# Input rows normalised inside the first layer of a two-layer Mamba stack, two chunks ahead, with a new chunk timetable

## The edit

`norm_input` is gone. In the first layer, chunk G normalises the rows of chunk G+2: SyncE loads them into `x_gate`, ScalarE makes sums, squares, the inverse deviation (by `Ln` and `Exp`) and the scaling in 15 steps in given slots, GpSimd makes the bias, TensorE turns them (a new kind of tile, `norm`), and ScalarE stores them to `xt`. The input of the chunk's own gate is loaded into the same `x_gate` afterwards, at group 22 in place of 3. Chunks 0 and 1 are normalised ahead of and within the prologue. The order of the products, the slots in which their results are taken, GpSimd's sums and products and the skip and y tiles have new places in both layers.

```diff
-ORDER = [("conv_half", 0, 0), ("conv_half", 1, 0), ("delta", 4, 0), ("conv", 0, 0), ("conv_half", 2, 0), ("delta", 5, 0),
...
+ORDER = [('conv_half', 0, 0), ('conv_half', 1, 0), ('delta', 4, 0), ('conv', 0, 8), ('conv_half', 2, 0), ('delta',
+         5, 0), ('conv', 1, 0), ('conv_half', 3, 0), ('delta', 6, 0), ('conv', 2, 0), ('delta', 7, 0), ('conv_half',
+         4, 0), ('conv', 3, 0), ('conv_half', 5, 0), ('conv', 4, 0), ('conv_half', 6, 0), ('conv', 5, 0),
+         ('conv_half', 7, 0), ('conv', 6, 0), ('conv', 7, 0), ('norm', 0, 0), ('out', 0, 0), ('norm', 1, 8),
+         ('x_proj', 0, 0), ('norm', 2, 0), ('norm', 3, 0), ('turn_c', 0, 0), ('out', 1, 0), ('delta_next', 0, 0),
+         ('delta_next', 1, 0), ('out', 2, 0), ('delta_next', 2, 0), ('delta_next', 3, 4), ('out', 3, 0), ('gate', 0,
+         4), ('gate', 1, 0), ('gate', 2, 0), ('gate', 3, 0), ('gate', 4, 0), ('gate', 5, 0), ('gate', 6, 0),
+         ('gate', 7, 0)]
...
+TAKE_LATER = {('out', 0): -1, ('gate', 0): 1, ('gate', 2): 2, ('delta_next', 0): -1, ('conv', 5): -1, ('delta', 5): -1}
+SILU_LATER = (1, 2, 4, 3)
+V_SUM_AT = (11, 10, 11, 11, 11, 11, 11, 9, 9, 9, 11, 11, 11, 10, 11, 9)
+JOIN_AT = (41, 72)
-W_AT = {17: ("sum", 2), 21: ("product", 2), 25: ("sum", 3), 29: ("product", 3),
-        49: ("sum_next", 0), 53: ("product_next", 0), 57: ("sum_next", 1), 61: ("product_next", 1)}
+W_AT = {13: ('sum', 2), 19: ('product', 2), 25: ('sum', 3), 27: ('product', 3), 47: ('sum_next', 0), 51:
+        ('product_next', 0), 56: ('sum_next', 1), 63: ('product_next', 1)}
+NORM_SLOTS = (10, 11, 13, 14, 20, 22, 25, 27, 28, 30, 31, 51, 52, 53, 56)
+NORM_STEPS = [("sum", j) for j in range(J)] + [("mean", 0)] + [("square", j) for j in range(J)] + [("log", 0), ("rstd", 0)] + [
+              ("scale", j) for j in range(J)]
+BIAS_AT = 22
-Y_AT = ((116, 118, 120, 122), (22, 24, 26, 28))
-SKIP_AT = ((7, 4, 5, 6), (30, 33, 36, 39))
+Y_AT = ((116, 118, 120, 122), (22, 25, 27, 29))
+SKIP_AT = ((7, 4, 5, 8), (31, 33, 35, 38))
-WEIGHT = {"x_proj": 1.1, "delta": 1.25, "delta_next": 1.25, "turn_c": 0.5, "state": 0.55, "skip": 1.05, "y": 0.55}
+WEIGHT = {"x_proj": 1.1, "delta": 1.25, "delta_next": 1.25, "turn_c": 0.5, "norm": 0.5, "state": 0.55, "skip": 1.05, "y": 0.55}
...
 # SyncE
+                if k == 1 and kind.norms:
+                    if not kind.first:
+                        sp.wait_ge(proj_done, proj_base(G, kind) + C_PROJ)
+                    load_rows(G + NORM_AHEAD, PROLOGUE_NORMED)
-                if k == 3:
+                if k == (22 if kind.norms else 3):
                     sp.wait_ge(z_set, G * 2 + C_Z)
+                    if kind.norms:
+                        sp.wait_ge(proj_done, proj_base(G, kind) + (kind.place[LAST_NORM] + 1 + C_PROJ))
                     load_x(x_gate, G, kind.layer, xgate_in)
...
 # TensorE
+        def turn_rows(out, X, k):
+            if k == 0:
+                pe.wait_ge(rows_normed, X + 1)
+            for j in range(J):
+                mm = pe.transpose(out[:, j * P:(j + 1) * P], x_gate[:, j, k * P:(k + 1) * P], ident[:])
+            mm.then_inc(proj_full, 1)
...
 # ScalarE
+        def norm(X, what, j):
+            step = X * 11
+            if what == "sum":
+                if j == 0:
+                    act.wait_ge(rows_in, X * 16 + 16)
+                act.activation(x_gate[:, j, :], x_gate[:, j, :], ACT.Copy, accum_out=neg_mean[:, j:j + 1]).then_inc(norm_step, 1)
...
+            if what == "square":
...
+                act.activation(stage[:], x_gate[:, j, :], ACT.Square, bias=neg_mean[:, j:j + 1],
+                               accum_out=spread[:, j:j + 1]).then_inc(norm_step, 1)
...
+            if what == "scale":
+                if j == 0:
+                    act.wait_ge(norm_step, step + 11)
+                    act.wait_ge(bias_set, X + 1)
+                at = X * J + j
+                ins = act.activation(x_gate[:, j, :], x_gate[:, j, :], ACT.Identity, scale=rstd[:, at:at + 1], bias=nmr[:, at:at + 1])
...
+        def store_turned(src, X, k, freed):
+            out = x_conv[:, k, :] if X == 0 else conv_in[:, k % 2, 3:3 + T]
+            if X > 0 and k > 1:
+                act.wait_ge(xt_stored[k % 2], X * (KD // 2) * 16 + 16)
+            act.copy(out, src).then_inc(proj_done, 1)
+            act.wait_ge(proj_done, freed)
+            act.dma_start(d["xt"][X, :, k, :], out).then_inc(xt_stored[k % 2], 16)
...
+        for slot in NORM_AT:
+            norm(0, *NORM_AT[slot])
+        for k in range(KD):
+            store_turned(first_tile(n), 0, k, n + 1 + C_PROJ)
+            n += 1
+        late = list(NORM_AT.values())
         for b in range(0, NB, 2):
...
+            for what, j in late[(0, 5, 9, 11)[b // 2]:(5, 9, 11, 15)[b // 2]]:
+                norm(1, what, j)
+        for k in range(KD):
+            store_turned(first_tile(n), 1, k, n + 1 + C_PROJ)
+            n += 1
```

More of the change, by code:

```diff
@@ L35 @@
 RING = 2
-ORDER = [("conv_half", 0, 0), ("conv_half", 1, 0), ("delta", 4, 0), ("conv", 0, 0), ("conv_half", 2, 0), ("delta", 5, 0),
[L42 to L47, removed]
+ORDER = [('conv_half', 0, 0), ('conv_half', 1, 0), ('delta', 4, 0), ('conv', 0, 8), ('conv_half', 2, 0), ('delta',
[6 more added lines that the diff above has]
+         ('gate', 7, 0)]
+PRODUCTS = {"delta": 1, "conv_half": KD, "conv": TAPS, "out": NB, "x_proj": NB, "delta_next": 1, "turn_c": 1, "gate": KD, "norm": 1}
 SLOTS_BODY = GROUPS * HB
@@ L104, in timetable @@
         if kind == "conv":
-            earliest = end_of["conv_half", x] + CONV_LAG
+            earliest = max(earliest, end_of["conv_half", x] + CONV_LAG + TAKE_LATER.get(("conv_half", x), 0))
         if kind == "x_proj":
-            earliest = end_of["conv", NB - 1] + TAKE_LAG + 1
+            earliest = end_of["conv", NB - 1] + TAKE_LATER.get(("conv", NB - 1), 0) + TAKE_LAG + SILU_LATER[1] + 1
         if kind in ("turn_c", "delta_next"):
-            earliest = end_of["x_proj", 0] + XDBL_LAG
+            earliest = end_of["x_proj", 0] + XDBL_LAG + TAKE_LATER.get(("x_proj", 0), 0)
         slots = []
@@ L120, in timetable, with tiles @@
         end = end_of[kind, x] = slots[-1]
+        late = end + TAKE_LAG + TAKE_LATER.get((kind, x), 0)
         if kind == "conv_half":
-            take[end + TAKE_LAG - TAPS_LEAD].append(("taps", x, i))
-        take[end + TAKE_LAG].append((kind, x, i))
+            take[late - TAPS_LEAD].append(("taps", x, i))
+        take[late].append((kind, x, i))
         if kind.startswith("delta") and x % 2 == 1:
             for q, part in enumerate(("exp", "ln")):
-                take[end + TAKE_LAG + 1 + q].append((part + kind[5:], x // 2, i))
+                take[late + 1 + q].append((part + kind[5:], x // 2, i))
         if kind == "conv" and x % HB == HB - 1:
-            take[end + TAKE_LAG].append(("silu_u", x // HB, i))
+            take[late + SILU_LATER[x // HB]].append(("silu_u", x // HB, i))
         if kind == "gate" and x % HB == HB - 1:
-            take[end + TAKE_LAG].append(("silu_z", x // HB, i))
+            take[late + SILU_LATER[2 + x // HB]].append(("silu_z", x // HB, i))
     return work, take, end_of
 WORK, TAKE, END_OF = timetable()
-def tiles(first, last):
-    kept = [i for i, (kind, _, _) in enumerate(ORDER) if not (first and kind in NOT_FIRST or last and kind in NOT_LAST)]
+def tiles(first, last, norms):
+    kept = [i for i, (kind, _, _) in enumerate(ORDER)
+            if not (first and kind in NOT_FIRST or last and kind in NOT_LAST or kind == "norm" and not norms)]
     return {i: n for n, i in enumerate(kept)}, len(kept)
-PROJ_TILES, PROJ_FIRST = tiles(False, False)[1], tiles(True, False)[1]
-PROJ_PROLOGUE = 2 * NB + 1 + 1 + HB
+PROJ_PROLOGUE = 2 * NB + 1 + 1 + HB + NORM_AHEAD * KD
 V_AT = (0, 3)
 HALF_Q = STATES // 2
-SUM_LAG_Q = 11
 V_BUFFER = (0, 1, 2, 1, 2, 1, 2, 1, 2, 1, 0, 1, 0, 1, 0, 1)
@@ L217, with __init__ @@
 class Kind:
-    def __init__(self, layer, at_start=False, at_end=False, over=False):
+    def __init__(self, layer, at_start=False, at_end=False, over=False, norms=False):
         self.layer = layer
@@ L225, in __init__ @@
         self.layer_next = layer + self.leaves
-        self.place, self.n_tiles = tiles(self.first, self.last)
+        self.norms = norms
+        self.place, self.n_tiles = tiles(self.first, self.last, norms)
         self.turns = FIRST_TURNS if self.first else END_TURNS if over else ALL_TURNS
@@ L230, in has @@
     def has(self, what):
-        return not (self.first and what in NOT_FIRST or self.last and what in NOT_LAST)
+        return not (self.first and what in NOT_FIRST or self.last and what in NOT_LAST or what == "norm" and not self.norms)
 def all_chunks(eng, run):
@@ L238, in all_chunks @@
         start, end = layer * NC, layer * NC + NC - 1
-        run(start, Kind(layer, at_start=True))
+        run(start, Kind(layer, at_start=True, norms=layer == 0))
         for G in range(start + 1, end):
-            run(G, Kind(layer))
```

(119 more changed lines are left out.)

9 lines of the change are left out of this document (6 added, 3 removed).

## The computation

```python
def _mamba_block(x, W_in, w_c, b_c, W_x, W_dt, b_dt, A_log, Dp, W_out):   # D_INNER 1024, D_STATE 16, D_CONV 4
    xz = jnp.einsum('bld,ed->ble', x, W_in)
    xc, z = jnp.split(xz, 2, axis=-1)
    ...
    u = jax.nn.silu(xc).transpose(0, 2, 1)        # xc after a causal convolution of 4 taps, per channel
    x_dbl = jnp.einsum('bld,ed->ble', u, W_x)
    dt, Bm, Cm = jnp.split(x_dbl, [DT_RANK, DT_RANK + D_STATE], axis=-1)
    delta = jax.nn.softplus(jnp.einsum('blr,dr->bld', dt, W_dt) + b_dt)
    A = -jnp.exp(A_log)
    dA = jnp.exp(jnp.einsum('bld,dn->bldn', delta, A))
    dBu = jnp.einsum('bld,bln,bld->bldn', delta, Bm, u)
    ...                                           # h = dA_t * h + dBu_t along the sequence, y_t = sum_n h * C_t
    y = ys.transpose(1, 0, 2) + u * Dp
    y = y * jax.nn.silu(z)
    return jnp.einsum('bld,od->blo', y, W_out)

x = x + _layernorm(attn(_layernorm(x)))           # attn: two _mamba_blocks, then + its own input
x = x + _layernorm(ffn(_layernorm(x)))            # ffn: soft mixture of 16 experts
```

## Where the time went without the edit

| | us |
|---|---|
| median of 3 runs (lowest, highest) | 8282.85 (8280.65, 8285.81) |
| profiled execution, its own time | 8274.51 |
| its span | 8272.7 |
| VectorE (DVE) busy | 7510.0 (91%) |
| TensorE (PE) busy | 7286.1 (88%) |
| GpSimd (POOL) busy | 6706.9 (81%) |
| ScalarE (ACT) busy | 5880.2 (71%) |

### Its profile

How to read it: one execution, slowest core, us unless ns; L and a number is a source line. 1 busy time by engine, 2 the same in 40 slices (tenths; PEclk the granted TensorE clock), 3 DMA queues, 4 the chain that set the end, 5 groups by cost and what they waited for, 6 DMA issues and landing times. The chain is left out here.

```text
span 8272.7 us, 103474 instructions
## 1 busy us (share of the span) xinstructions
PE 7286.1 (88%) x31688; PEld 4150.8 (50%) x31688; DVE 7510.0 (91%) x8674; ACT 5880.2 (71%) x10830; POOL 6706.9 (81%) x2890
## 2 busy tenths in 40 slices
PE   5799999999999999998999999999999999877896
PEld 3455555545545555555554554555555555445753
DVE  2799999999999999999999999999999999986617
ACT  5777777777777777777777777777777777754415
POOL 0799999999999999998999999999999999971103
PEclk7899999999999999999999999999999999987789
DMA  5111111111111111121111111111111111115424
GB/s 194 56 47 52 53 53 53 54 54 54 54 49 53 54 54 47 51 65 62 64 53 54 53 54 48 54 53 52 48 52 52 54 54 54 48 37 183 184 97 152
DMA packets 223327, 550.39 MB, mean 67 GB/s; under 512 B 26273, under 2 KB 26529, under 8 KB 201825
## 3 DMA queue, kind: packets, MB, share of 16 engines
q1 hardware_dynamic: 196448, 459.30, 17.9%
q10 hardware_dynamic: 26368, 84.95, 2.6%
HBM read 442.44 MB, written 101.71 MB: 66 GB/s over the span
## 5 line engine op out<-in xcount | busy, mean ns | idle before, releaser
L951 POOL TENSOR_TENSOR bu<-w,b_rep 128x1024 f32<-128x1024 f32 x2048 | 4808.1, 2365 | 634.3 <-DVE h L1029 633.8
L1029 DVE TENSOR_TENSOR_SCAN h<-decay,h_last,bu 128x512 f32<-128x512 f32 x3840 | 4803.6, 1270 | 91.5 <-ACT decay L746 91.5
L746 ACT ACTIVATE decay<-delta,neg_a 128x512 f32<-128x512 f32 x4096 | 2790.2, 691 | 816.3 <-DVE h L1029 788.5
L537 PEld LDWEIGHTS turn<-ident_m,h 128*128 128x128 f32 x16384 | 1936.3, 142 | 2836.1 <-DVE acc L1049 1622.6
L537 PE MATMUL turn<-ident_m,h 128*128 128x128 f32 x16384 | 2569.9, 281 | 527.1 <-DVE acc L1049 498.9
L1049 DVE SCALAR_TENSOR_TENSOR acc<-turn,c_now,acc 128x512 f32<-128x512 f32 x3072 | 2234.4, 727 | 67.4 <-PE turn L537 67.2
L762 ACT ACTIVATE prod<-turn,c_now 128x512 f32<-128x512 f32 x1024 | 701.9, 685 | 547.5 <-PE turn L537 440.1
L966 POOL TENSOR_TENSOR prod<-prod 128x1024 f32<-128x1024 f32 x448 | 1056.9, 2359 | 8.7 <-ACT prod L762 8.7
L466 PE MATMUL proj<-conv_in,conv_diag 128*128 128x512 f32 x2048 | 1022.4, 595 | 18.5 <-ACT halo L680 18.5
L466 PE MATMUL proj<-x_conv,w_in 128*128 128x512 f32 x2048 | 1014.8, 594 | 18.1 <-DMA x_conv<-xt 17.9
L466 PE MATMUL proj<-zy,w_out 128*128 128x512 f32 x2048 | 1028.5, 604 | 0.9 <-DVE zy L1058 0.9
(11 more groups left out here) (170 smaller groups left out, 5844.4 us busy)
## 6 DMA issues: line engine op xcount, KB each, us to landing
b_rep<-b_rows SPq DMA_DIRECT2D x1024, 256.0 KB, 3.2
x_conv<-xt SPq DMA_DIRECT2D x32, 1024.0 KB, 7.0
x_gate<-xt SPq DMA_DIRECT2D x32, 1024.0 KB, 7.0
xt<-stage ACTq DMA_DIRECT2D x128, 256.0 KB, 2.4
x_n<-in_x_dram SPq DMA_DIRECT2D x16, 1024.0 KB, 5.6
xt<-xt_n ACTq DMA_DIRECT2D x16, 1024.0 KB, 4.1
x_l<-in_x_dram SPq DMA_DIRECT2D x16, 1024.0 KB, 6.4
mt_l<-xt SPq DMA_DIRECT2D x16, 1024.0 KB, 6.3
```

What stands on the lines that cost most here:

```text
L537: mm = pe.transpose(out[:, b * P:(b + 1) * P], h[:, (G * GROUPS + k) % H_RING, b, j * P:(j + 1) * P], ident[:])
L746: act.activation(decay[:, (G * SLOTS_BODY + s) % DEC_RING, :], delta[:, blk, :], ACT.Exp, scale=neg_a[:, n, blk:blk + 1]).then_inc(decay_s ...
L951: pool.tensor_tensor(bu[:, (G * PAIRS + s // 2) % BU_RING, :, :], w[:, blk:blk + 2, :], b_rep[:, g % B_RING, :].unsqueeze(1).to_broadcast( ...
L1029: dve.tensor_tensor_scan(h[:, (G * GROUPS + k) % H_RING, b, :], decay[:, (G * SLOTS_BODY + s) % DEC_RING, :], bu[:, (G * PAIRS + s // 2) % ...
```

## A guess before measuring

VectorE was taken to set the pace in the two layers. From 8282.85 us, 107 us off for the start and 14 us net in the layers (42 won, 28 lost) gave 8162 us, with 8110 to 8210 us holding it 8 times in 10.

## Measured

The edit saved 2.5% of the run time.

The kernel after takes 8071.3 us (median of 4 runs, 8069.74 to 8072.89) where the kernel before takes 8281.75 us (4 runs, 8276.62 to 8285.81): a ratio of 0.9746, 95% interval 0.9729 to 0.9763, or 210 us less. The profiled spans differ by 204.0 us, 8272.7 and 8068.7; the profiled execution of the kernel before, 8274.51 us, was 7 us shorter than its median.

The account below looks back on a forecast made before the run.

Parts of the forecast that it names:

- The direction: Whole kernel: faster with chance 0.95, same 0.02, slower 0.03.
- the account of the start: Ahead of the first scan: first product 121 us earlier, at about 25 us, less 14 us on the way, 107 us gained.
- the term for the new timetable: In all 32 chunks: wins back at most VectorE's 4.6 us lost in each; taken as 1.3 us each, 42 us.
- 14 us for chunk 1: Between first product and first scan: normalising chunk 1 adds 10 us of delayed round and 4 us for turned tiles.
- The 10 us for delayed convolution rounds: Between first product and first scan: chunk 1, normalised between the convolutions, delays the next round by an estimated 10 us.
- The cost of the rows in the layer: First layer, 14 chunks: added ScalarE and TensorE work makes VectorE lose 2 us more in each, 28 us.
- The rival that was feared: Rows land late, ScalarE and VectorE stand still 8 us in each of 14 chunks: 8288 us; slower given 0.03.

## Looking back

### Why the prediction was wrong, and what was right in it

The forecast was 8162 us (8110 to 8210); the kernel takes 8071.3 us, 210 us less than before, and below the range. The direction was right and the account of the start nearly so. The step that failed is the term for the new timetable: it was put at 1.3 us a chunk, 42 us in all, and it gave 3.0 us a chunk, 95.6 us. By itself this puts the time below the range: 8162 - 54 = 8108 us.

**The main cause in two parts.** About 117 us come from the stage that is gone, and most of the rest from the new order of TensorE's and ScalarE's work. The four combinations, timed (us):

| | old timetable | new timetable |
|---|---|---|
| rows normalised in a stage ahead | 8280.35 | 8182.59 |
| rows normalised inside the first layer | 8224.58 | 8071.3 |

The last was timed in another session than the first three, with the kernel before at 8281.75 us in place of 8280.35. The timetable alone, with the stage left in place, wins 98 us; with the rows inside it wins 153 us, since it also absorbs most of their cost. Moving the rows inside wins 111 us under the new timetable (by the traces 115.8 us at the start, less 7.7 us in the layer, and 1.9 us behind it), and only 56 us under the old. In that fourth kernel, rows inside under the old timetable, the four turned tiles of the rows were put in without room of their own, so its time holds for this placing and not for the best one that the old order allows.

**The start: right, 10 us too careful.** The forecast put the first product at about 25 us and allowed 14 us for chunk 1 on the way to the first scan, 107 us gained in all. The product started at 21.33 us and the way grew by 7.6 us: 117.1 us gained. How the 14 us were split was wrong. The 10 us for delayed convolution rounds didn't come: ScalarE did chunk 1's sums and squares between its other work, and TensorE paused once among those products, for 0.24 us. The scaling, the turning and the storing, put at 4 us, held up the silu by 8.7 us (ScalarE ended the convolutions at 77.75 us and began the silu's table load at 86.47 us; in the kernel before the load followed within 0.02 us). TensorE's products ahead of that took 1.8 us less than before and the projection of x behind it 0.7 us more.

**The cost of the rows in the layer: mis-sized.** The forecast allowed 2 us in each of 14 chunks, 28 us. It was 7.7 us (the first layer lasts 3541.5 us with rows, 3533.8 us with the same timetable and none), seen as one wait of 0.48 us for a turned tile. ScalarE is busy for 178.9 us of such a chunk against 169.2 us without rows, TensorE for 204.7 against 202.7 us. With the old timetable, and the tiles placed as said, the rows cost 71.5 us in the first layer, nearly all of it VectorE's waits for turned tiles, 67.7 us against 15.3 us in the same 2400 us; about 18 us of it, by my estimate, fell in chunks in which TensorE's clock went down.

**The timetable: the step that failed.** The forecast said that it could win back at most the 4.6 us that VectorE lost in a chunk (the rows it read give 36.4 us in 8.05 chunks, 4.5 us), and took 1.3 us in each of 32 chunks, 42 us, without a reason for that share. With the stage left in place the two layers together became 7171.1 - 7075.5 = 95.6 us shorter, 3.0 us a chunk, so the bound held and the share was too small. The rows of the trace of before held a better one: more than half of the 4.5 us was one wait of 2.48 us, in every chunk, behind a softplus and a silu that stood next to each other on ScalarE. A steady chunk went from 223.57 to 221.02 us. Of these 2.55 us, 4.53 - 2.32 = 2.2 us are waits, and the other 0.34 us are in VectorE's busy time, 219.12 against 218.78 us. The records of its instructions overlap by 0.08 us where one follows the other without a wait; three waits fewer give about 0.25 of the 0.34 us by this, an estimate. 32 x 2.55 is 82 us.

The remaining 14 us were out of the forecast's sight, which had read one window in the first layer. Nine chunks of the second layer lost 6.0 us, with an added wait of 1.49 us, and took 225.2 us in place of 223.6, and these are the chunks in which TensorE's granted clock was 0.5 for 3.4 us behind the projection of x. Under the new timetable no chunk in the middle of a layer is longer for its clock.

**None of the moves timed alone carries it.** With only that softplus and silu moved apart in the old kernel the time was the same (ratio 0.9993, 0.9984 to 1.0003): the 2.48 us wait fell to 1.13, but another rose from 0.30 to 1.08 us, and chunks with the low clock behind the projection of x came 19 times in place of 9; at full clock a chunk was 0.5 us shorter. With the skip tiles (u * Dp) moved as well it was 26 us less, and VectorE then waited 1.17 us for the copy of C. Put back alone in the new kernel, the softplus and the silu cost 45 us. With GpSimd's old places put back, and the stage left in place, the kernel took 8182.54 us against 8182.59 us: they are worth nothing that these runs can tell. That the gain sits in the timetable of TensorE and ScalarE is shown; how it divides among the other moves of those two engines isn't settled, and it wasn't tried further.

**How the miss of 91 us divides**: 54 us are the timetable, 20 us the rows in the layer and 10 us the start. The last 6 us or so lie between the profiled executions, on which these terms are read, and the medians.

**The rival that was feared**, ScalarE standing still because rows land late, did not come: in the first layer no wait of ScalarE for the loaded rows is in the trace, and the chunks with rows are 0.8 us longer than those without.

**A table load costs what the trace shows.** In the kernel before, each silu has a load of its function's table ahead of it and a load of the old table behind it, 1.28 us each, and the next operation starts 0.01 to 0.02 us behind a load. The Trainium skill, page "ScalarE: Activation LUTs", section "What ACT_TABLE_LOAD costs", gives about 1283 ns for the load, which this trace agrees with, and a drain of about 1380 ns on top, which it doesn't: ScalarE's operation ended at 2101.72 us, the load ran from 2101.74 and the silu began at 2103.03. By the measurement a silu with both loads blocks the decays for 4.5 us.

### What to carry to other kernels

When one engine is 98% busy, list its few waits in one period of the steady state, each with its size and place, in more than one window and in each stage: their sum bounds what a new order can win, and a single large one says more than a mean share. Put TensorE's granted clock beside each period, as a chunk that is longer than its neighbours may be nothing but a short stretch at the lower clock. Expect the loss to move when one wait is removed, and credit an order as a whole until single moves are timed. Work that is moved into a full loop is cheap or dear by where it is put: the same normalising cost 0.5 us a chunk under one timetable and 5.1 us under another, which had no room set aside for its turned tiles.

### What the runs showed that was not expected

The steady state of the same code has two periods, and TensorE's clock makes the difference. In the kernel before, nine chunks of the second layer took 225.2 us and the others 223.6 us, with one wait of 1.49 us there or not. The same few microseconds behind the projection of x, first in a short chunk and then in a long one (a row of --windows has the length, each engine's busy time, and behind them the granted clock, here 1.00 and 0.51):

```profile
1941.50:1945.00 3.50, 3.50 (x18) 2.11 (x17) 3.50 (x4) 2.48 (x6) 3.50 (x3) 1.00 0.07 21
1942.12 1.88 PE L466 MATMUL proj<-zy,w_out 128*128 128x512 f32 x4
...
4632.20:4635.70 3.50, 3.50 (x11) 2.42 (x11) 3.31 (x3) 2.25 (x6) 3.50 (x3) 0.51 0.09 25
4633.61 2.90 PE L466 MATMUL proj<-zy,w_out 128*128 128x512 f32 x4
4636.99 0.75 DVE L1049 SCALAR_TENSOR_TENSOR acc<-turn,c_now,acc 128x512 f32<-128x512 f32 x1 [1.48 <-PE turn L537]
```

Four products of the output projection take 2.90 us in place of 1.88 us, the lower of the clock's two levels (1.2 GHz in place of 2.4 GHz), and the turned tile behind them reaches VectorE 1.48 us late. All nine long chunks have this stretch of 3.4 us and no other chunk in the middle of a layer has it. With the softplus moved apart the periods alternated, at 223.0 and 224.6 us, and again the long ones are those with the stretch. The new timetable has such stretches as well, in a third to a half of its chunks, but they stand some 90 us behind the copy of `xdbl`, where VectorE waits for nothing: those chunks take the same 221.0 us. What decides in which chunk the clock falls isn't shown: TensorE pauses 0.7 and 1.18 us just ahead of this place in the short chunks as in the long ones.

The faster kernel has a loss of its own: VectorE waits 1.40 us in nearly every chunk for a copy of C of 0.21 us that stands on ScalarE behind the copies of two skip tiles and the making of four convolution diagonals (the weights of one block's taps), 43.2 us in 31 chunks. Leaving the skip tile at its old place wasn't tried with the new order.
